# Relation coefficients of a graph layer made on TensorE instead of VectorE, with the edge types fetched from a table in DRAM

### What does this kernel compute?

```python
# x [6250, 256] f32; src, dst, edge_types [206250], dst sorted; basis [4, 256, 256]; comp [8, 4]
h = relu(layernorm(x))
W = einsum('rb,bio->rio', comp, basis)
h_all = einsum('ni,rio->nro', h, W)
msgs = h_all[src, edge_types]
agg = segment_sum(msgs, dst, num_segments=6250)
z = gelu(agg + h @ loop_w + h_bias + h)
out = x + layernorm(z) * ln_gamma + ln_beta
```

### Which lines change?

- In the start phase, the types, as floats and before they are transposed, are stored to `typ_table` in DRAM (1664 rows of 128).
- Once per superstep SyncE fetches 80 rows of it as `kinds`: partition 8t + r holds rows 5t to 5t + 4, the same for each of the 8 relations r.
- VectorE compares `kinds` (128 x 640) with the relation of each partition, at group 4.
- TensorE multiplies the result by `comp_diag` (`comp` in blocks on a diagonal), 5 products of 128 x 64 columns into `p_out[REST]`, at group 8, and VectorE copies 128 x 264 of it into `w_coef`.
- The coefficients of superstep 0 are made as before, and four small operations make `relation` and `comp_diag` behind them.
- The turn of the tile SHARED is at group 7 instead of group 8.

```diff
-    TURNS = ((2, (AHEAD_ACT, AHEAD_DVE)), (6, (FULL_DVE, FULL_ACT)), (8, (SHARED,)), (9, (LAST_ACT,)))
+    TURNS = ((2, (AHEAD_ACT, AHEAD_DVE)), (6, (FULL_DVE, FULL_ACT)), (7, (SHARED,)), (9, (LAST_ACT,)))
+    COEFS = 8
+    KT = P // NR
+    KBL = -(-ST // KT)
...
+            def list_kinds(s):
+
+                types = typ_table[bass.ds(s * ST, KBL * KT), :].rearrange("(t k) e -> t (k e)", t=KT)
+                sp.dma_start(kinds.rearrange("p k e -> p (k e)"),
+                             types.unsqueeze(1).to_broadcast([KT, NR, KBL * P])).then_inc(s_kind, 16)
...
                     list_ahead(s + 1)
+                    hold(sp, s_which, s)
+                    list_kinds(s + 1)
                     fetch_rows(s, 3 * LOADS, P)
...
+            def make_coefficients(s):
+
+                hold(pe, s_which, s)
+                if not (isinstance(s, int) and s == 1):
+                    hold(pe, s_coef, s - 1)
+                if isinstance(s, int) and s - 1 == BUILD:
+                    pe.wait_ge(s_hTe, BLOCKS)
+                if with_columns(s - 1):
+                    hold(pe, s_ev, (s - 1 - COL0) * NEV + len([1 for at, _ in TURNS if at < COEFS]))
+                to = p_out[REST][:, 0:KT * KBL * NB].rearrange("p (t k b) -> p k t b", k=KBL, b=NB)
+                for k in range(KBL):
+                    last = nc.tensor.matmul(to[:, k, :, :], which[:, k, :], comp_diag, start=True, stop=True)
+                last.then_inc(s_cpe, 1)
...
                     turn_before(s, j)
+                    if groups == SG and j == COEFS:
+                        make_coefficients(s + 1)
                     group(s, j, groups)
...
+                if i == 3:
+                    act.wait_ge(s_flt, 4)
+                    act.dma_start(typ_table.rearrange("(b t) e -> t b e", t=P), rawf[TYP][:, :, :]).then_inc(s_typtab, 16)
...
-                nc.vector.tensor_tensor(typ_comp[:, 0:ST, :, :],
-                                        typ_is[:, 0:ST, :].unsqueeze(2).to_broadcast([P, ST, NB, NR]),
-                                        w_comp.unsqueeze(1).to_broadcast([P, ST, NB, NR]),
-                                        ALU.mult).then_inc(s_coef, 1)
...
-                nc.vector.tensor_reduce(w_coef.rearrange("p t b -> p (t b)"),
-                                        typ_comp[:, 0:ST, :, :].rearrange("p t b r -> p (t b) r"),
-                                        AX, ALU.add).then_inc(s_coef, 1)
...
+            def compare_types(s):
+
+                hold(dve, s_kind, s * 16)
+                if not (isinstance(s, int) and s == 1):
+                    dve.wait_ge(s_cpe, s - 1)
+                nc.vector.tensor_tensor(which.rearrange("p k e -> p (k e)"), kinds.rearrange("p k e -> p (k e)"),
+                                        relation[:, :].to_broadcast([P, KBL * P]), ALU.is_equal).then_inc(s_which, 1)
+
+            def keep_coefficients(s):
+
+                hold(dve, s_cpe, s)
+                dve.wait_ge(s_M, s * SG)
+                nc.vector.tensor_copy(w_coef.rearrange("p t b -> p (t b)"), p_out[REST][:, 0:ST * NB]).then_inc(s_coef, 1)
...
-                    elif groups == SG and j == SG - 2:
-                        coefficients(s + 1)
...
                     if groups == SG and j == RELATIONS:
-                        relations(s + 1)
+                        compare_types(s + 1)
+                    if groups == SG and j == COEFS:
+                        keep_coefficients(s + 1)
```

More of the change, by code:

```diff
@@ L95, in build_rgcn @@
     EB = -(-NT // P)
+    assert KT * NR == P and S_LAST * ST + KBL * KT <= EB * P
     FULL_T, REST_E = E // P, E % P
@@ L113, in build_rgcn @@
     row_table = nc.dram_tensor("row_table", [S_LAST, P], I32, kind="Internal").ap()
+    typ_table = nc.dram_tensor("typ_table", [EB * P, P], F32, kind="Internal").ap()
     agg_table = nc.dram_tensor("agg_table", [AGG_ROWS, DB], F32, kind="Internal").ap()
@@ L210, in build_rgcn @@
         typ_comp = typ_comp_mem[:, :].rearrange("p (t b r) -> p t b r", b=NB, r=NR)
+        assert 2 * KBL * P <= ST * NB * NR
+        kinds = typ_comp_mem[:, 0:KBL * P].rearrange("p (k e) -> p k e", e=P)
+        which = typ_comp_mem[:, KBL * P:2 * KBL * P].rearrange("p (k e) -> p k e", e=P)
+        at = 2 * KBL * P
+        comp_diag = typ_comp_mem[:, at:at + KT * NB].rearrange("p (t b) -> p t b", b=NB)
+        relation = typ_comp_mem[:, at + KT * NB:at + KT * NB + 1]
+        assert at + KT * NB + 1 <= ST * NB * NR
         here = sb("here", [P, 2, GT, WIN])
@@ L315, in build_rgcn @@
         s_rows = sem("s_rows")
+        s_coef0 = sem("s_coef0")
+        s_diag = sem("s_diag")
         s_coef = sem("s_coef")
+        s_typtab = sem("s_typtab")
+        s_kind = sem("s_kind")
+        s_which = sem("s_which")
+        s_cpe = sem("s_cpe")
         s_here = sem("s_here")
@@ L582, in _ @@
                 list_columns(COL0)
+                sp.wait_ge(s_typtab, 16)
+                sp.wait_ge(s_coef0, 3)
+                list_kinds(1)
                 for s in range(1, COL0):
+                    sp.wait_ge(s_which, s)
+                    list_kinds(s + 1)
                     for k in range(BLOCKS):
@@ L802, in turn_before @@
                             columns_copied(s, i)
+                        if at > COEFS:
+                            hold(pe, s_coef, s + 1)
                         if n:
@@ L815, in superstep @@
                             pe.wait_ge(s_res[1], BUILD - 1)
+                            pe.wait_ge(s_coef, BUILD)
                         turn_blocks(batch_of(j))
                     turn_before(s, j)
+                    if groups == SG and j == COEFS:
+                        make_coefficients(s + 1)
                     group(s, j, groups)
@@ L1209, in _, with first_coefficients @@
             comp_b = comp_sb[:, :, :].rearrange("p r b -> p b r")
-            def relations(s):
-                if not (isinstance(s, int) and s == 0):
-                    dve.wait_ge(s_coef, s * 3)
+            def first_coefficients():
+                by_relation = typ_is[:, 0:KT * NB, :].rearrange("p (t b) r -> p t b r", b=NB)
+                of_row = ident[:, :].rearrange("p (t r) -> p t r", r=NR)
                 nc.vector.tensor_tensor(typ_is[:, 0:ST, :],
-                                        typT[:, bass.ds(s * ST, ST)].unsqueeze(2).to_broadcast([P, ST, NR]),
+                                        typT[:, 0:ST].unsqueeze(2).to_broadcast([P, ST, NR]),
                                         w_rel.unsqueeze(1).to_broadcast([P, ST, NR]),
-                                        ALU.is_equal).then_inc(s_coef, 1)
-                dve.wait_ge(s_coef, s * 3 + 1)
+                                        ALU.is_equal).then_inc(s_coef0, 1)
+                dve.wait_ge(s_typtab, 16)
+                dve.wait_ge(s_coef0, 1)
                 nc.vector.tensor_tensor(typ_comp[:, 0:ST, :, :],
@@ L1222, in relations @@
                                         w_comp.unsqueeze(1).to_broadcast([P, ST, NB, NR]),
-                                        ALU.mult).then_inc(s_coef, 1)
[L1225 to L1229, removed]
+                                        ALU.mult).then_inc(s_coef0, 1)
+                dve.wait_ge(s_coef0, 2)
                 nc.vector.tensor_reduce(w_coef.rearrange("p t b -> p (t b)"),
@@ L1231, in coefficients @@
                                         typ_comp[:, 0:ST, :, :].rearrange("p t b r -> p (t b) r"),
-                                        AX, ALU.add).then_inc(s_coef, 1)
+                                        AX, ALU.add).then_inc(s_coef0, 1)
+                dve.wait_ge(s_const, 5)
+                dve.wait_ge(s_coef0, 3)
+                nc.vector.tensor_tensor(typ_is[:, 0:KT, :], of_row, iota_rel[:, :].unsqueeze(1).to_broadcast([P, KT, NR]),
+                                        ALU.mult).then_inc(s_diag, 1)
@@ new lines, in first_coefficients @@
+                dve.wait_ge(s_diag, 1)
+                nc.vector.tensor_reduce(relation[:, :], typ_is[:, 0:KT, :].rearrange("p t r -> p (t r)"),
+                                        AX, ALU.add).then_inc(s_diag, 1)
+                dve.wait_ge(s_diag, 2)
+                nc.vector.tensor_tensor(by_relation, of_row.unsqueeze(2).to_broadcast([P, KT, NB, NR]),
+                                        comp_b.unsqueeze(1).to_broadcast([P, KT, NB, NR]), ALU.mult).then_inc(s_diag, 1)
+                dve.wait_ge(s_diag, 3)
@@ new lines, in first_coefficients @@
+                nc.vector.tensor_reduce(comp_diag[:, :, :].rearrange("p t b -> p (t b)"), typ_is[:, 0:KT * NB, :],
+                                        AX, ALU.add).then_inc(s_diag, 1)
+            def compare_types(s):
[4 more added lines that the diff above has]
+                                        relation[:, :].to_broadcast([P, KBL * P]), ALU.is_equal).then_inc(s_which, 1)
@@ L1247, in make_M @@
                 g = s * SG + j
-                if j == 0:
-                    hold(dve, s_coef, s * 3 + 3)
```

(7 more changed lines are left out.)

### What did one profiled run look like?

The page is one execution under the profiler, slowest core; times in us unless marked ns, Lnnn a source line. Parts: engine busy times, 40 slices in busy tenths (PEclk is TensorE's granted clock), DMA queues, the critical chain, the costliest instruction groups (busy, mean ns, idle before and its releaser), DMA issues.

```text
span 1859.3 us, 54263 instructions
## 1 busy us (share of the span) xinstructions
PE 1300.4 (70%) x8021; PEld 1196.2 (64%) x8021; DVE 1289.5 (69%) x8514; ACT 1333.3 (72%) x10140; POOL 1388.3 (75%) x1485
## 2 busy tenths in 40 slices
PE   2387777667676677786776767777757677767676
PEld 1376666667666666676766766667657666667566
DVE  6983147677677786776776766767767767767673
ACT  4753328887787777877778777777787777777783
POOL 7777777777777777777777777777777777777773
PEclk7697788888889898887887988978888789788888
DMA  9734734444434444434444444344344444443442
GB/s 332 262 107 140 211 114 117 125 117 118 125 116 117 124 115 119 125 109 125 116 117 125 116 118 125 114 118 123 109 125 117 117 124 116 117 125 108 126 118 68
DMA packets 113717, 239.69 MB, mean 129 GB/s; under 512 B 30013, under 2 KB 64586, under 8 KB 113432
## 3 DMA queue, kind: packets, MB, share of 16 engines
q0 software_dynamic: 70208, 191.76, 35.8%
q1 hardware_dynamic: 41964, 39.07, 6.8%
q10 hardware_dynamic: 1260, 6.40, 0.8%
HBM read 224.31 MB, written 12.81 MB: 128 GB/s over the span
## 4 chain that ended last, share of the span: by engine, by line
POOL 51%; issue 23%; DVE 7%; PE 6%; ACT 6%; DVEq 3%; DMA 2%; ACTq 1%; POOLq 1%; SPq 0%
POOL gath L641 51%; DVE early L1387 5%; PE p_sum L760 4%; ACT early L1004 2%; DVEq L1372 2%; ACT dstT L1004 2%; DMA early<-h_table 1%; PE p_out L710 1%; DMA gath<-h_table,src_now 1%; ACTq L996 1%; DVE M L1253 1%; PE p_out L774 1%; POOL hT L641 1%; ACT L893 0%; DVE acc L1352 0%
## 5 line engine op out<-in xcount | busy, mean ns | idle before, releaser
L641 POOL DMA_INDIRECT gath<-h_table,src_now x1397 | 1322.4, 947 | 425.9 <-issue 420.1
L760 PE MATMUL p_sum<-M,gath 128*128 128x128 f32 x6400 | 962.0, 320 | 360.1 <-DMA gath<-h_table,src_now 217.4
L760 PEld LDWEIGHTS p_sum<-M,gath 128*128 128x128 f32 x6400 | 930.0, 233 | 392.9 <-issue 289.2
L1004 ACT COPY early<-hT 128x2 f32 x6848 | 671.6, 190 | 189.7 <-issue 187.8
L1387 DVE TENSOR_TENSOR early<-hT,p_wide 128x2 f32<-128x2 f32 x6848 | 518.0, 152 | 41.8 <-issue 39.5
L1352 DVE TENSOR_TENSOR acc<-acc,p_sum 128x256 f32 x269 | 113.0, 420 | 383.7 <-issue 190.6
L1004 ACT COPY dstT<-hT 128x2 f32 x2688 | 262.3, 190 | 101.1 <-issue 101.0
L1253 DVE TENSOR_TENSOR M<-here,p_wide 128x768 f32<-128x768 f32 x269 | 255.2, 949 | 69.2 <-issue 63.7
L710 PE MATMUL p_out<-basis_sb,acc 128*128 128x256 f32 (+1 forms) x784 | 183.9, 389 | 10.7 <-DVE acc L1352 10.6
L710 PEld LDWEIGHTS p_out<-basis_sb,acc 128*128 128x128 f32 (+1 forms) x784 | 152.7, 196 | 35.7 <-issue 12.7
L1239 DVE TENSOR_TENSOR here<-dloc,p_wide 128x192 f32<-128x192 f32 x269 | 93.3, 347 | 3.2
(11 more groups left out here) (114 smaller groups left out, 712.6 us busy)
## 6 DMA issues: line engine op xcount, KB each, us to landing
gath<-h_table SPq DMA_DIRECT2D x2688, 1.0 KB
gath<-h_table,src_now POOLq DMA_INDIRECT x1397
hT<-in_x SPq DMA_DIRECT2D x8, 768.0 KB, 10.5
h_table<-hT ACTq DMA_DIRECT2D x8, 768.0 KB, 7.4
x_nt<-in_x SPq DMA_DIRECT2D x48, 128.0 KB
h_nt<-h_table SPq DMA_DIRECT2D x48, 128.0 KB
early<-h_table SPq DMA_DIRECT2D x48, 128.0 KB, 3.4
out<-y_nt SPq DMA_DIRECT2D x48, 128.0 KB
```

The source lines that it names most:

```text
L641: pool.indirect_dma_start(to, None, table, bass.IndirectOffsetOnAxis(ap=index, axis=0)).then_inc(semaphore, 16)
L760: last = nc.tensor.matmul(p_sum[j % MS][:, half * P:(half + 1) * P], rows_at(s, j)[:, t, half * P:(half + 1) * P], M[:, j % MS, t, :, :].r ...
L1004: done = nc.scalar.copy(gT[i][:, :, e:e + 1], hT[:, :, bass.ds(at[k], 1)])
```

### How fast was the old version?

| what | value |
|---|---|
| time, median of 3 | 1860.64 us (1860.57 to 1860.68) |
| profiled execution, its own time | 1861.05 us |
| its span | 1859.3 us |
| granted TensorE clock, mean | 0.838 |
| busy: PE / PEld / DVE / ACT / POOL | 70% / 64% / 69% / 72% / 75% |
| chain that ended last, by engine | POOL 51%, issue 23%, DVE 7%, PE 6%, ACT 6% |
| `typ_comp` multiply, 128x2112, x25 | 58.8 us, 2353 ns each |
| `typ_comp` reduce to 128x264, x25 | 58.8 us, 2351 ns each |

### Did it help?

The edit cost 1.4% of the run time.

The changed kernel took 1886.91 us (median of 4 runs, 1884.73 to 1890.02) against 1860.61 us of the kernel before beside it: 1.0142 times as long, 95% interval 1.0129 to 1.0155. It is slower by 26 us.

The account below looks back on a forecast made before the run. The prediction took GpSimd's gathers to bound the kernel, with the only gain at the end, where ScalarE's shift moves forward: 1860.6 - 1.6 = 1859.0 us, between 1856 and 1862.5, with a chance of 0.70 for within 0.2%.

Parts of the forecast that it names:

- bound by GpSimd: From 87.2 to 1834.3 us GpSimd starts 1397 gathers, one every 1.25 us; the last should again start near 1834 us.
- freed VectorE time as idle time behind the gathers: VectorE is freed of some 4 us per superstep, 100 us of busy time, nearly all becoming idle time behind the gathers.
- Only behind the last full superstep does VectorE lie on the chain.: At the end, VectorE's reduce at 1806.47 delays the last flush, for which ScalarE's shift waited 1.62 us.
- 5.4 us of VectorE work per superstep that goes: On VectorE, per superstep: a compare of 0.70 us, a multiply of 2.35 us and a reduce of 2.35 us go.
- about 1.25 us that comes: On VectorE: a compare of 640 elements, about 0.85 us, and a copy of 264 from PSUM, about 0.4 us.
- ScalarE's shift of `acc` at the end can move forward by 1.6 us: ScalarE's column copies end at 1812.23, so its shift at 1813.86 gains 1.6 us at most; TensorE's backlog moves with it.
- strongest way to a slower kernel: New compare, both inputs in SBUF, holds up GpSimd 0.85 us in 24 supersteps: 20 us more, 1881 us; slower: chance 0.14.
- TensorE's products at group 8: Five short products come on TensorE at group 8, about 1 us.

### Why was the prediction wrong?

The prediction was 1859.0 us; the changed kernel took 1886.91 us. The main cause: VectorE now waits at group 4 of each superstep for a fetch that SyncE issues only behind 96 row copies. In the profile 21 such waits come to 92.6 us, 4.4 us each, and they close a ring of 74.3 us per superstep: the compare releases the normalization of the node tiles, this ScalarE's column copies, these SyncE's next row copies, and behind them stands the next fetch. With nothing but the compare moved to group 6 the kernel took 1.0005 times the time before instead of 1.0142, and with the fetch and its wait alone added to the kernel before it took 1.0256 times.

- The prediction took the kernel to be bound by GpSimd, with freed VectorE time as idle time behind the gathers. This was true of the kernel before, and it still describes the kernel with the wait removed. But it was taken to mean that nothing else could matter, and this is the step that failed: "Only behind the last full superstep does VectorE lie on the chain." In the kernel before, the work behind the gathers was late after superstep 2 and caught up only because its superstep took 72.0 us and GpSimd's 73.9, so it gained 1.9 us per superstep. The change turned 72.0 into 74.3, and 20 supersteps without catching up made the last shift 23.1 us later.
- The prediction set 5.4 us of VectorE work per superstep that goes against about 1.25 us that comes. The sizes held: VectorE's busy time fell by 98 us where 100 were forecast, the compare took 0.83 us and the copy 0.44. But the sum counted only busy times. It put the fetch at nothing, though the new compare depends on it, and did not look at its place in SyncE's queue. That term was worth some 25 us, the difference between 1.0142 and 1.0005.
- The prediction's one gain was that ScalarE's shift of `acc` at the end can move forward by 1.6 us. In the changed kernel this was buried, as the shift came at 1836.96 instead of 1813.86. With the fetch at the head of SyncE's superstep and the compare's second input in PSUM the kernel took 0.9990 times the time before, 1.65 us less, and its last shift began at 1812.67. The size fits, though the gathers also ended 1.2 us earlier there, and the two were not separated; the agreement can be luck.
- As the strongest way to a slower kernel the prediction named that the compare, with both inputs in SBUF, holds up GpSimd, for 20 us in all. The mechanism exists, but a compare costs something only when a gather starts within it. In the changed kernel four gathers were stretched, by 1.1 us together, so it is not what made it slower. With the fetch at the head of SyncE's superstep 15 gathers were held, by some 5 us together, and moving the compare's second input to PSUM took the ratio from 1.0019 to 0.9990. The size of 20 us took every compare to cost its full length.
- The added transfers (320 KB per superstep) and TensorE's products at group 8 left no loss to explain: the kernel that has them all, without the wait and the stalls, is not slower than the one before.

### What carries over to other kernels?

When work moves to data that another engine fetches, price the place of the fetch in that engine's queue, not only its size: 0.6 us of issue cost some 25 us here, because some 37 us of row copies with their loads of addresses stood ahead of it and the waiting engine released the next of those copies. In a pipeline with a ring of buffers compare the period of each stage, not only the waits of the slowest: a stage that was late once and is 1.9 us faster per superstep has only that to give before its lateness stays to the end. And where GpSimd sets the pace, having one input of this compare in PSUM instead of SBUF ended stalls of the gathers that had come to some 5 us.

### What did the runs show of the hardware?

A gather of GpSimd that starts within a VectorE compare with both inputs in SBUF is held back. In the profiles of the four kernels with such compares, all 42 gathers that started 0.05 to 0.66 us after the start of one ended 0.81 to 0.83 us after its end; the longest took 1.59 us instead of 0.95. For instance, compares ended at 1036.56 and 962.03 us, the gathers at 1037.38 and 962.84. A gather that started 0.71 us or more after the compare's start, or before it, kept its 0.95 us; so did one that started 0.02 us after it (1629.95 against 1629.93 us), and there the compare took 0.88 us instead of 0.82. With one input in PSUM the longest gather from `h_table` took 0.958 us. The Trainium skill, page "SBUF — State Buffer", section "Who interferes with whom", states that "A DVE instruction with two SBUF inputs contends with a GpSimd instruction that reads SBUF"; the runs agree, as a gather has its row numbers in SBUF. The same section infers that generating the descriptors of a DMA needs the write interface, while such an operation takes only the read interface; here indirect gathers were held all the same. Whether it is the reading of the row numbers that is held was not tested.

A fetch of 320 KB into 128 partitions, each row of the table read for 8 of them, landed 3.9 us after its issue in the middle of the changed kernel. One row copy cost SyncE 0.32 us and one load of 32 addresses 2.1 us, so that 96 rows hold its queue for some 37 us (96 x 0.32 + 3 x 2.1) of a 74 us superstep.
